# Low parts between variances and roots, another order of ScalarE's first copies, and a second bank for one step of values

### Which function is being tuned?

```python
x = x + tanh(g_xattn[0]) * L0_xattn(layernorm(x), ctx_1024, cos, sin, ...)   # the change acts in here
x = x + tanh(g_ffn[0])   * L0_ffn(layernorm(x), ...)
x = x + tanh(g_xattn[1]) * L1_xattn(layernorm(x), ctx_1024, ...)
x = x + tanh(g_ffn[1])   * L1_ffn(layernorm(x), ...)

def L0_xattn(latents, context, cos, sin, ...):      # B=2, 512 latents, 1024 context rows, D=256
    lat = layer_norm(latents, ln_lat_g, ln_lat_b)
    ctx = layer_norm(context, ln_ctx_g, ln_ctx_b)
    q = heads(lat @ Wq)                             # 16 heads of 64
    k, v = split(ctx @ Wkv)
    k = apply_rope(heads(k), cos, sin)              # [x1*cos - x2*sin, x2*cos + x1*sin]
    attn = clip(einsum('bhnd,bhsd->bhns', q, k) * 64**-0.5, -11, 11)
    out = softmax(attn) @ heads(v)
    return out.reshape(...) @ Wo + bo
```

### Which lines change?

In the preparation, five of the eight subtractions that make the context's low parts move forward on VectorE: two between the variances and the normalising of the second group, three between those of the third. In the first rotary steps ScalarE's list has another order: the copy of value step 0 stands before the first rounding of keys, the copy of step 1 before the second swap, and the second rounding of keys comes last. Value step 3 is projected into the PSUM bank `acc` instead of `den`, so it waits for the first low part of the queries (which reads `acc`) instead of the copy of step 2; the first attention product, which writes `acc`, waits for four copies of values.

```diff
--- before.py
+++ after.py
@@ -332,11 +332,15 @@
             normalise(0)
             statistics(1)
             variances(1)
+            for c in CTX[0:2]:
+                low(c)
             normalise(1)
             statistics(2)
             variances(2)
+            for c in CTX[2:5]:
+                low(c)
             normalise(2)
-            for c in CTX:
+            for c in CTX[5:]:
                 low(c)
             for n in range(KC):
                 latents_hi(n)
@@ -455,6 +459,11 @@
             pair, b = n // NB, n % NB
             return 8 * (pair // 2) + 4 * b + kt // 2
 
+        def values_bank(t):
+
+
+            return acc if t == 3 else den
+
         def values_left(t):
 
             quad, b, g = t // 8, t % 8 // 4, t % 4
@@ -550,7 +559,9 @@
 
                 quad, b, first = t // 8, t % 8 // 4, 2 * (t % 4)
                 n = t // 2 - AHEAD
-                if t > 0:
+                if t == 3:
+                    pe.wait_ge(s_qs, 1)
+                elif t > 0:
                     pe.wait_ge(s_values, t)
                 if t % 2 == 1 and n > 0:
                     pe.wait_ge(s_rden, 2 * n)
@@ -562,7 +573,7 @@
                 for i in range(2):
                     at = b * SK + (first + i) * P
                     for c, (x, w, k) in enumerate(passes):
-                        mm = pe.matmul(den[:, i * 2 * P:(i + 1) * 2 * P], x[:, k, at:at + P], w[:, k, :],
+                        mm = pe.matmul(values_bank(t)[:, i * 2 * P:(i + 1) * 2 * P], x[:, k, at:at + P], w[:, k, :],
                                        start=c == 0, stop=c == len(passes) - 1)
                 mm.then_inc(s_vproj, 1)
 
@@ -585,6 +596,7 @@
                         pe.wait_ge(s_values, value_step(n, kt) + 1)
                     if kt == 0:
                         pe.wait_ge(s_out_t, n + 1)
+                        pe.wait_ge(s_values, 4)
                     slot = values[value_step(n, kt) % VALUE_SLOTS]
                     for h in range(2):
                         rows = slice(h * DH0, (h + 1) * DH0)
@@ -715,7 +727,7 @@
                 act.wait_ge(s_vproj, t + 1)
                 if t >= VALUE_SLOTS:
                     act.wait_ge(s_av, 4 + values_left(t - VALUE_SLOTS))
-                act.activation(values[t % VALUE_SLOTS][:, :, :, :].rearrange("p t g d -> p (t g d)"), den[:, :], ACT.Copy) \
+                act.activation(values[t % VALUE_SLOTS][:, :, :, :].rearrange("p t g d -> p (t g d)"), values_bank(t)[:, :], ACT.Copy) \
                     .then_inc(s_values, 1)
 
             def output_out(n):
@@ -745,13 +757,13 @@
             act.activation(K["gates"][:, :], K["gates"][:, :], ACT.Tanh)
             swap_keys(0, 0)
             queries_hi(0)
+            values_out(0)
             keys_hi(0, 0)
-            values_out(0)
+            values_out(1)
             swap_keys(0, 1)
-            values_out(1)
-            keys_hi(0, 1)
             values_out(2)
             values_out(3)
+            keys_hi(0, 1)
 
             for n in range(SECTIONS):
                 more = n + 1 < SECTIONS
```

### What did one profiled run look like?

How to read it: one execution, slowest core, us unless ns; L and a number is a source line. 1 busy time by engine, 2 the same in 40 slices (tenths; PEclk the granted TensorE clock), 3 DMA queues, 4 the chain that set the end, 5 groups by cost and what they waited for, 6 DMA issues and landing times. The chain is left out here.

```text
span 789.6 us, 10927 instructions
## 1 busy us (share of the span) xinstructions
PE 708.6 (90%) x3871; PEld 384.1 (49%) x3872; DVE 642.4 (81%) x915; ACT 477.6 (60%) x763; POOL 262.5 (33%) x317
## 2 busy tenths in 40 slices
PE   4369999999999999999989977776999999999888
PEld 3355555555555555555435853433344444444254
DVE  7846998999989998999887967958788888888054
ACT  3857667766767676667642345421677777777730
POOL 2005766666657766665663110001302000000000
PEclk9789999999999999999999989775899999999999
DMA  8000000000000000000168089935050000000001
GB/s 229 1 27 14 18 25 14 28 14 28 27 14 25 3 28 15 14 14 15 49 238 281 16 107 116 113 98 152 3 80 2 2 2 1 2 2 1 2 10 53
DMA packets 29885, 37.16 MB, mean 47 GB/s; under 512 B 7120, under 2 KB 20480, under 8 KB 29832
## 3 DMA queue, kind: packets, MB, share of 16 engines
q1 hardware_dynamic: 27556, 36.01, 19.6%
q10 hardware_dynamic: 2276, 0.46, 0.3%
HBM read 24.90 MB, written 11.04 MB: 46 GB/s over the span
## 5 line engine op out<-in xcount | busy, mean ns | idle before, releaser
L803 POOL TENSOR_TENSOR rot_pair_sum<-rot_probs 128x256 f32<-128x256 f32 x256 | 232.8, 942 | 170.0 <-DVE rot_probs L870 170.0
L1754 DVE TENSOR_REDUCE msk_row_max<-msk_wide 128x1 f32<-128x1024 f32 x128 | 150.8, 1220 | 25.4 <-PE msk_wide L1602 25.3
L1721 ACT ACTIVATE msk_probs<-msk_ring 128x512 f32<-128x512 f32 x256 | 134.3, 605 | 33.8 <-PE msk_ring L1613 33.6
L734 ACT ACTIVATE rot_probs<-rot_scores 128x1024 f32<-128x1024 f32 x128 | 124.2, 1025 | 35.9 <-PE rot_scores L577 29.9
L591 PE MATMUL rot_acc<-rot_probs,rot_values 128*64 128x512 f32 x512 | 123.2, 602 | 0.0
L870 DVE TENSOR_SCALAR rot_probs<-rot_probs 128x1024 f32<-128x1024 f32 x128 | 101.0, 800 | 13.5 <-ACT rot_probs L734 13.4
L1602 PE MATMUL msk_wide<-mk_keys,mq_queries 50*128 50x512 f32 x256 | 103.9, 495 | 7.7 <-DVE msk_row_max L1754 7.7
L1613 PE MATMUL msk_ring<-mq_queries,mk_keys 52*128 52x512 f32 x256 | 98.6, 461 | 10.7 <-ACT msk_probs L1721 10.2
L707 ACT ACTIVATE rot_swapped<-rot_proj 32x512 f32<-32x512 f32 x128 | 72.2, 564 | 34.9 <-PE rot_proj L545 33.4
L1613 PEld LDWEIGHTS msk_ring<-mq_queries,mk_keys 52*128 52x128 f32 x256 | 43.8, 188 | 81.1 <-ACT msk_probs L1721 56.3
L1636 PE MATMUL msk_acc<-msk_probs,kept_values 128*32 128x512 f32 x512 | 69.0, 611 | 1.2
(11 more groups left out here) (276 smaller groups left out, 1113.2 us busy)
## 6 DMA issues: line engine op xcount, KB each, us to landing
mk_keys<-scratch_keys_hi SPq DMA_DIRECT2D x8, 512.0 KB
scratch_attended_t<-rot_out_t SPq DMA_DIRECT2D x14, 256.0 KB, 2.0
prep_ctx_rows<-in_ctx SPq DMA_DIRECT2D x2, 1024.0 KB, 9.1
early_ctxT_hi<-scratch_attended_t SPq DMA_DIRECT2D x1, 2048.0 KB, 10.7
scratch_keys_hi<-early_latT_hi SPq DMA_DIRECT2D x8, 256.0 KB, 2.9
scratch_keys_lo<-early_latT_lo SPq DMA_DIRECT2D x8, 256.0 KB, 3.7
mk_keys<-scratch_keys_lo SPq DMA_DIRECT2D x4, 512.0 KB
early_ctxT_lo<-scratch_attended_t SPq DMA_DIRECT2D x1, 1536.0 KB, 14.0
```

What stands on the lines that cost most here:

```text
L734: act.activation(probs[kt % 4][:, :], scores[kt % 2][:, :], ACT.Exp, scale=DH0 ** -0.5) \
L803: last = pool.tensor_tensor(pair_sums[PAIR_SLOT[g]][:, at], first[:, at], second[:, at], ALU.add)
L1721: act.activation(probs[(4 * unit + j) % SLOTS][:, :], ring[score_item(u, j) % BANKS][:, :], ACT.Exp) \
L1754: dve.tensor_reduce(row_max[n % 2][:, qt, h:h + 1], wide[h][:, :], AX.X, ALU.max).then_inc(s_red, 1)
```

### What were the times without the change?

| what | value |
|---|---|
| time, median of 3 runs (range) | 793.08 us (792.53 to 793.33) |
| profiled execution: its time, its span | 791.42 us, 789.6 us |
| busy over the span: TensorE, VectorE, ScalarE, GpSimd | 708.6, 642.4, 477.6, 262.5 us |
| busy in 20 to 41 us: TensorE, VectorE, ScalarE | 7.49, 17.37, 16.27 of 21.00 us |
| busy in 41 to 60 us: TensorE, VectorE, ScalarE | 14.33, 8.12, 10.54 of 19.00 us |
| busy in 150 to 300 us: TensorE, VectorE, ScalarE | 150.00, 141.23, 102.87 of 150.00 us |
| granted TensorE clock in those three stretches | 0.71, 0.87, 1.00 |

### What was predicted before the run?

The prediction took preparation to be bound by VectorE at its end, with everything after the two shortened stretches waiting for them; 2.5 us from preparation plus 3.3 us from the first rotary steps made 5.8 us, forecast 787.3 us, range 785.4 to 789.6.

### Did it help?

The edit saved 0.63% of the run time.

| kernel | runs | median | range |
|---|---|---|---|
| before | 16 | 793.12 us | 792.29 to 801.61 us |
| changed | 16 | 787.84 us | 785.79 to 796.56 us |

The ratio is 0.9937, with a 95% interval of 0.9909 to 0.9964: 5.3 us in the medians, and 2.9 to 7.2 us by the interval. The profiled execution of the changed kernel took 789.6 us (span 787.8), only 1.8 us less than that of before. So the gain has to be read by stage.

A forecast was written before the change was run, and what follows sets the result against it.

The forecast's parts named there:

- Low parts into the two waits of VectorE for ScalarE's roots, 2.5 us net: End of preparation: five context low parts fewer save 3.06 us; less 0.4 overrun and about 0.1 waiting, 2.5 us are left.
- Two of three waits for copies of the values go, 3.3 us: First rotary steps: of TensorE's three waits, 3.4 us together, two go; first scores move from 58.36 to about 55.1, 3.3 us.
- At least 4.9 if ScalarE sets the pace of the first section: Rotary loop's first section: the first exponential moves only 2.4 us, so the total gain could be 4.9 instead of 5.8 us.
- The strongest way to a slower end: First section: the later second key half makes TensorE wait longer than both gains, about 795 us; slower had chance 0.03.
- So its gain should be kept: After the first rotary steps: TensorE shows no other waits up to 120 us, so its 3.3 us gain should be kept.

### Why was the prediction right in its sum and direction, and where it was off?

**Main cause.** The changed kernel is faster because TensorE's long rotary loop starts about 5.85 us earlier: 2.64 us because five of the eight context low parts no longer stand at the end of VectorE's list in the preparation, and 3.21 us because, of TensorE's three waits for copies of values out of the one bank, two are gone and the third fell from 1.56 to 0.69 us. With the low parts alone moved, the stretch from the second root to the first projection took 17.89 us instead of 20.52; with the rotary half alone, the stretch from there to the first scores took 12.86 us instead of 16.07; and in every kernel the loop behind it took 395.87 to 395.91 us, so it kept what it was given. These lengths come from one profiled execution of each kernel. The forecast was 5.8 us and 787.3 us; measured were 5.3 us in the medians and 787.84 us.

**Low parts into the two waits of VectorE for ScalarE's roots, 2.5 us net.** Right, 2.64 us. Two low parts fitted into the second wait (1.53 us before, 0.39 us left). Three did not fit into the third wait and delayed the normalising of x, by 0.26 us where 0.4 was expected. The wait on ScalarE's last latent copy costs 0.12 us (the four latent low parts take 2.62 instead of 2.50 us, and the last of them starts at 37.1 us, just behind the end of that copy at 37.02), where 0.1 was expected. The five parts less at the end are 3.01 us (4.90 to 1.89): 3.01 - 0.26 - 0.12 = 2.63.

**Two of three waits for copies of the values go, 3.3 us.** Right, 3.21 us, though the terms that were named do not add up to it. The wait before step 2 was said to stay at about 0.7 us. It measured 0.69 us, but did not stay: it had been 1.56 us, and was more than halved because ScalarE now copies step 1 ahead of the second swap. From 3.4 us of waiting to 0.7 is only 2.7 us, and the forecast did not say where the rest of its 3.3 us comes from. The traces show it: each wait that goes saves 0.26 us more than its idle time. Without a wait one pair of products starts 0.24 us after the other, though each is drawn 0.40 us long; ahead of a wait the last pair runs out alone (0.16 us), and behind it the first pair takes 0.1 us longer. So the waits of 0.88 and 0.94 us gave 1.14 and 1.20 us, and with the 0.87 us of the shortened one that is 3.21. The second swap of key halves started 0.93 us later against the first projection, where 0.8 was said. With ScalarE's new order of copies alone the steps became 1.73 us shorter, and with the second bank alone 1.19; they need each other for the last 0.3 us, since the new order moves part of the wait to the step that the bank frees. The Trainium skill, on the page "PSUM — Partial Sum Buffer", section "Summary: rules for kernel authors", says to aim a matmul at another bank while one is being read. The trace agrees: with the bank alone moved, the wait before step 3 went, and TensorE's waits for the copies fell from 3.4 to 2.4 us.

**"At least 4.9 if ScalarE sets the pace of the first section".** ScalarE's first exponential was to move by only 2.4 us, and in this lower case the loop would have moved no further. It did not come: the exponential moved 2.39 us against the first projection as forecast, and yet the loop kept the whole 3.21 us.

**The strongest way to a slower end**, about 795 us, was that the second half of the keys, now rounded last, holds TensorE in the first section. It did not come either: up to 120 us TensorE's only other wait is one of 0.2 us for the first turned keys.

**"So its gain should be kept".** TensorE showed no other wait up to 120 us, so the forecast took the gain as kept to the end. Right up to the end of the rotary block, where the lead is 6.00 us in the profiled executions (5.85 by stage, and 0.2 by an earlier start), and untested by the prediction behind it. There the profiled executions lose 4.2 us (5.3 us in the medians and 1.8 us between the two profiled ones make 3.5 of it a matter of which executions were profiled): 1.2 us where the same 32 feed-forward products take 8.71 instead of 7.47 us, 0.6 us where the query projections of the masked attention take 6.45 instead of 5.82, 1.68 us in a wait for a DMA, 1.9 us more in the first masked sections, whose products run at the low clock for longer (granted clock 0.62 instead of 0.86 from 556 to 563 us), and 1.3 us is given back in the last block. The range of 785.4 to 789.6 held the median of 16 executions, but single ones ran from 785.79 to 796.56 us. With everything behind the rotary block left out, executions lay within 0.5 us (before) and 1.3 us (changed) of each other, so that spread arises behind the block. The Trainium skill, on the page "TensorE: Matmul & The Clock Gate", section "Part 1: The HAM clock gate", says that TensorE's clock has a low and a full level, 1.2 and 2.4 GHz. The trace agrees: the granted clock was 0.50 from 41 to 46 us before the change and 1.00 from 150 to 300 us, and one group of eight products takes 1.93 us at a granted clock of 0.50 and 1.06 us at 1.00. How much of the spread is the clock and how much the DMA was not separated.

**The gap between 5.85 and 5.3 us.** The interval of the whole kernels (2.9 to 7.2 us) is too wide to call it a loss. With everything behind the rotary block left out of both kernels the medians differ by 5.05 us, and there the traces show 0.45 us paid to a clock that rose later in the first rotary steps and 0.3 us to a later second root.

### What carries over to other kernels?

Work with no reader nearby belongs into an engine's waits, and a block that runs over its wait can still pay: three low parts overran a wait and cost 0.26 us where they saved 1.8 at the end. When a loop is bound by one engine, a wait ahead of it is worth at least its full length (here 0.26 us more for each wait that went), and it can be sized from the starts of the instructions around it in one trace. To test parts of a change whose effect is smaller than the spread of the whole kernel, compare lengths between fixed rows of one execution, or cut the kernel behind the stage: here the two halves, each tried alone, gave 2.63 and 3.21 us, within 0.01 us of what the same stretches gave together, while their times had intervals 3.7 us wide.

### What did the runs show of the hardware that was not expected?

- A wait can hide a low clock. With everything behind the rotary block left out, TensorE started its first rotary steps at the low level after 7.5 us of idling in the kernel before and 4.8 us in the changed one (granted clock 0.50 from 41 to 46 us and 0.51 from 39 to 44), and stayed there longer than in the whole kernels: the last query products took 1.06 and 0.88 us instead of 0.62. The kernel before, whose three waits for copies became two, reached its first scores after 16.08 us all the same (16.07 in the whole kernel); the changed one, with one such wait, needed 13.31 instead of 12.86 us.
- In the whole kernels GpSimd makes the identity for the first transposes at 10.3 to 10.9 us after 9.2 to 9.8 us in which the trace shows nothing that it waited for; in the two kernels without what follows the rotary block it does so at 1.2 us. TensorE's first transposes came there at 8.2 and 8.7 us instead of 10.6 to 11.2. The cause was not tried.
- Every kernel of this study with an earlier start waited 0.9 to 1.9 us for a DMA before the first masked scores, where the one profiled execution of before shows no such wait. From the last rotary product to the end those five took 337.7 to 343.1 us, and the one of before 335.4, in an execution 1.7 us faster than its median. Whether that belongs to the earlier start or to single executions stays open.
